# Two-layer adaptive block with attention and experts: the start, the first head and the change of batch put in another order

## The diff under test

Five things are put in another order, and one is added.

- Start: x of the second group is loaded ahead of the first head's Q and K weights; three of its four tiles have their statistics taken ahead of the first modulation columns, and only one chunk of the first group is transposed ahead of these columns instead of three.
- The fourth group's statistics stand earlier on VectorE, and its normalisation goes from ScalarE to GpSimd.
- The gate rows go to memory, come back, and the first output weights are loaded ahead of both stores of h1, and their scaling moves from the middle of the first head to its end.
- At the change of batch, slot H has its own order (PLACE[2]): the output tiles stand between the V, Q and K projections instead of behind them. Statistics, stores and loads of acc go by pairs of tiles instead of groups of four, inside the slot; the last pair's statistics and both groups' variances are taken in slot H + 1.
- Fourteen 128x128 products of the identity with itself stand ahead of the first modulation row; nothing reads them.

```diff
@@ -212,20 +212,25 @@
 
         PLACE = [{name: k for k, name in enumerate(names.split())} for names in (
             "q0 z1 v0 z0 o4 o5 v1 v2 v3 o6 Q1 K1 K0 o7 o0 o1 o2 o3",
-            "q0 z1 z0 o4 o5 o6 Q1 K1 K0 o7 o0 o1 o2 o3")]
+            "q0 z1 z0 o4 o5 o6 Q1 K1 K0 o7 o0 o1 o2 o3",
+            "q0 z1 v0 z0 o4 o5 v1 o6 v2 o7 v3 o0 Q1 o1 K1 K0 o2 o3")]
+
+        CHANGE = 2
+
+        PAIRS = [4, 6, 0, 2]
 
         ROUND = [{name: k for k, name in enumerate([n for n in place if n[0] != "o"])} for place in PLACE]
         K0, K1, Q1, Q0 = range(4)
 
         def first_of(U, par):
-            return 16 * U + 2 * par + 3
+            return 16 * U + 2 * (par % 2) + 3
 
         def bank_of(par, name):
-            return ps_x[(2 * par + 3 + PLACE[par][name]) % 4][:, :]
+            return ps_x[(2 * (par % 2) + 3 + PLACE[par][name]) % 4][:, :]
 
 
         def rounded_before(U, par):
-            return 8 * U + (3 if par else 1)
+            return 8 * U + (3 if par == 1 else 1)
 
         SLOT_31 = first_of(ATT - 1, 1)
         OUT_31 = ["q0", "z1", "z0"] + [f"o{t}" for t in (4, 5, 6, 7, 0, 1, 2, 3)]
...
@@ -415,8 +421,8 @@
             sp.dma_start(x_sb[:, 0], tiles(x_in, 0)).then_inc(x_loaded[0], 16)
             load_mod(0, wmod_a[:, 0])
             load_mod(1, wmod_a[:, 1])
+            sp.dma_start(x_sb[:, 1], tiles(x_in, 1)).then_inc(x_loaded[1], 16)
             load_head(wqk_raw[:, :, :, :].rearrange("p k c n -> p (k c n)"), 0, 0, wqk_loaded, 2)
-            sp.dma_start(x_sb[:, 1], tiles(x_in, 1)).then_inc(x_loaded[1], 16)
             sp.dma_start(x_b1[:, 0], tiles(x_in, NG)).then_inc(x_loaded[NG], 16)
             load_wv(0, 0)
             sp.dma_start(x_b1[:, 1], tiles(x_in, NG + 1)).then_inc(x_loaded[NG + 1], 16)
@@ -437,13 +443,13 @@
                     sp.dma_start(h1_dram[part, :, :, g * W:(g + 1) * W], h[:, :, g * W:(g + 1) * W].bitcast(F32)) \
                       .then_inc(h1_stored, 16)
 
-            store_h1(0)
             sp.wait_ge(bank_emptied, GATES + 1)
             sp.dma_start(rows_dram.rearrange("v b (c p) -> (v b c) p", p=P), gate_T[:, :]).then_inc(rows_stored, 16)
-            store_h1(1)
             sp.wait_ge(rows_stored, 16)
             sp.dma_start(ga_row[:, :], rows_dram[0, 0:1, :].to_broadcast([P, D])).then_inc(ga_loaded, 16)
             load_head(wo_raw[:, :], 0, 3, wo_loaded)
+            store_h1(0)
+            store_h1(1)
             load_wv(1, 2)
             load_qk(2, 2)
             sp.wait_ge(bank_filled, ROW_4 + 1)
@@ -474,17 +480,39 @@
                 sp.wait_ge(wo_scaled, H)
                 sp.dma_start(ga_row[:, :], rows_dram[0, 1:2, :].to_broadcast([P, D])).then_inc(ga_loaded, 16)
 
-            slot(H, 2, 0, (H // 2 + 1, 2), between=gate_b1)
-            sp.wait_ge(bank_emptied, first_of(H, 0) + PLACE[0]["o7"] + 1)
-            sp.dma_start(tiles(x2_dram, 1), acc[:, TPG:QT, :]).then_inc(x2_stored[1], 16)
-            sp.wait_ge(bank_emptied, first_of(H, 0) + PLACE[0]["o3"] + 1)
-            sp.dma_start(tiles(x2_dram, 0), acc[:, 0:TPG, :]).then_inc(x2_stored[0], 16)
+            def store_x2(k):
+
+                t = PAIRS[k]
+                sp.wait_ge(bank_emptied, first_of(H, CHANGE) + PLACE[CHANGE][f"o{t + 1}"] + 1)
+                sp.dma_start(x2_dram[0, t * P:(t + 2) * P, :].rearrange("(t p) d -> p t d", p=P), acc[:, t:t + 2, :]) \
+                  .then_inc(x2_stored[k], 16)
+
+            def load_x_b1(k):
+
+                t = PAIRS[k]
+                sp.wait_ge(x2_stored[k], 16)
+                sp.wait_ge(ln_stat, TPG * TG + 2 * k + 2)
+                sp.dma_start(acc[:, t:t + 2, :], x_in[1, t * P:(t + 2) * P, :].rearrange("(t p) d -> p t d", p=P)) \
+                  .then_inc(x_b1_loaded[k], 16)
+
+            load_wo(H, 0)
+            load_wv(H // 2 + 1, 2)
+            gate_b1()
+            move_probs(H, 1)
+            store_x2(0)
+            move_probs(H, 0, before_last=lambda: sp.wait_ge(wqk_split, H + 2))
+            load_qk(H + 2, 2, waited=True)
+            store_x2(1)
+            load_x_b1(0)
+            store_x2(2)
+            load_x_b1(1)
             load_wo(H + 1, 1)
-            for k in range(2):
-                sp.wait_ge(x2_stored[1 - k], 16)
-                sp.wait_ge(ln_stat, TPG * (TG + k + 1))
-                sp.dma_start(acc[:, TPG * (1 - k):TPG * (2 - k), :], tiles(x_in, NG + 1 - k)).then_inc(x_b1_loaded[1 - k], 16)
-            slot(H + 1, 3)
+            store_x2(3)
+            load_x_b1(2)
+            move_probs(H + 1, 1)
+            load_x_b1(3)
+            move_probs(H + 1, 0, before_last=lambda: sp.wait_ge(wqk_split, H + 3))
+            load_qk(H + 3, 3, waited=True)
             with sp.Fori(0, TURNS) as it:
                 slot(SECOND_LOOP + 2 * it, 2 * it + 4, 2 * it + 2, (H // 2 + it + 2, 2 * it + 4))
                 slot(SECOND_LOOP + 2 * it + 1, 2 * it + 5, 2 * it + 3)
...
@@ -617,6 +645,10 @@
             for g in range(NG):
                 for j in range(1, TPG):
                     nc.gpsimd.memset(turned[g][:, :, TPG * g + j, 0:j, :], 0.0).then_inc(turned_zeroed, 1)
+            pool.wait_ge(ln_shift, TG)
+            for t in range(TPG):
+                nc.gpsimd.tensor_scalar(x_b1[:, 1, t], x_b1[:, 1, t], rstd[:, TG - 1, t:t + 1], shift[:, TG - 1, t:t + 1],
+                                        ALU.mult, ALU.add).then_inc(x3_ready, 1)
             for g in range(NG):
                 for dc in range(DC):
                     pool.wait_ge(h1_hi_done, DC * g + dc + 1)
@@ -624,8 +656,8 @@
                     nc.gpsimd.tensor_tensor(lo, lo.bitcast(F32), h1_hi[:, dc, g * W:(g + 1) * W].bitcast(F32),
                                             ALU.subtract).then_inc(h1_lo_done, 1)
             split_qk(1, FIRST_K0 + 1)
+            split_wv(1, V_3 + 1)
             split_wo(0, None)
-            split_wv(1, V_3 + 1)
             split_probs(0, 1)
             slot(1, 1)
             with pool.Fori(0, TURNS) as it:
...
@@ -838,12 +870,11 @@
             start_affine(1, (3,))
             start_proj(FIRST_Q0, Q0)
             layer_norm_apply(2, x_b1[:, 0], x_b1[:, 0])
+            start_proj(FIRST_Q1, Q1)
             layer_norm_sd(3)
-            start_proj(FIRST_Q1, Q1)
             start_affine(2, (0, 1, 2))
             start_hi(2, (0, 1, 2))
             start_affine(2, (3,))
-            layer_norm_apply(3, x_b1[:, 1], x_b1[:, 1])
             start_hi(2, (3,))
             start_proj(FIRST_K1, K1)
             start_affine(3, (0,))
...
@@ -985,15 +1016,20 @@
             dve.wait_ge(ident_0, 1)
             v.tensor_tensor(sc_cols[:, :, 0:B], sc[:, :, :], cT[:, :, :], ALU.mult).then_inc(silu_step, 1)
 
-            def layer_norm_stats(G, src):
-
-                for t in range(TPG):
+            def tile_stats(G, src, tiles_of):
+                for t in tiles_of:
                     v.bn_stats(st[:, G, t], src[:, t]).then_inc(ln_stat, 1)
+
+            def group_var(G):
                 for t in range(TPG):
                     dve.wait_ge(ln_stat, TPG * G + t + 1)
                     v.bn_aggr(mv[:, G, t], st[:, G, t]).then_inc(ln_agg, 1)
                 dve.wait_ge(ln_agg, TPG * (G + 1))
                 v.tensor_scalar_add(sd[:, G], mv[:, G, :, 1], EPS).then_inc(ln_var, 1)
+
+            def layer_norm_stats(G, src):
+                tile_stats(G, src, range(TPG))
+                group_var(G)
 
             def layer_norm_rstd(G):
                 dve.wait_ge(ln_sd, G + 1)
...
@@ -1126,17 +1161,24 @@
                 def out(t):
                     name = f"o{t}"
                     place = PLACE[par][name] if has_next else OUT_31.index(name)
-                    add_out(U - 1, 1 - par, t, at + place, ps_x[(2 * par + 3 + place) % 4][:, :])
+                    out_ready(t)
+                    add_out(U - 1, 1 - par % 2, t, at + place, ps_x[(2 * (par % 2) + 3 + place) % 4][:, :])
 
                 def proj(name, k):
                     proj_rest(at + PLACE[par][name], rounded(name), k, bank_of(par, name))
 
                 def z(g):
-                    z_rest(U - 1, 1 - par, rounded(f"z{g}"), g, bank_of(par, f"z{g}"))
+                    z_rest(U - 1, 1 - par % 2, rounded(f"z{g}"), g, bank_of(par, f"z{g}"))
 
                 def values(k):
-                    if par == 0:
+                    if par != 1:
                         v_rest(rounded(f"v{k}"), k, bank_of(par, f"v{k}"))
+
+                def finished(k):
+
+                    t = PAIRS[k]
+                    dve.wait_ge(bank_emptied, at + PLACE[par][f"o{t + 1}"] + 1)
+                    tile_stats(TG + k // 2, acc[:, t - t % TPG:t - t % TPG + TPG], (t % TPG, t % TPG + 1))
 
                 M(7)
                 M(6)
...
@@ -1161,6 +1202,25 @@
                 M(1)
                 M(0)
                 scale_wo(U, b)
+                if par == CHANGE:
+                    out(6)
+                    values(2)
+                    T(1)
+                    T(0)
```

(106 more changed lines are left out.)

## The program it belongs to

```python
x = L0_attn_x                                    # (2, 1024, 512) fp32
mod = (_silu(L0_c) @ L0_wmod).reshape(2, 6, 1, -1)
sa, ca, ga, sb, cb, gb = (mod[:, k] for k in range(6))
ga = (2 * (ga >= 0) - 1) * jnp.maximum(jnp.abs(ga), 0.25)
gb = (2 * (gb >= 0) - 1) * jnp.maximum(jnp.abs(gb), 0.25)
h = _layernorm(x, axis=-1) * (1 + ca) + sa
x = x + ga * _L0_attn_ref(h, W_K, W_Q, W_V, W_O)     # 16 heads of 128, causal
h = _layernorm(x, axis=-1) * (1 + cb) + sb
x = x + gb * _L0_ffn_ref(h, ...)                     # 8 experts of 256, 6 routed and 2 shared
return x
```

## The kernel as it stood

| | before |
|---|---|
| median of 3 runs | 1749.11 us (1748.72 to 1749.36) |
| the profiled execution's own time | 1742.31 us |
| its span in the profile | 1740.5 us |
| PE (TensorE) busy | 1683.4 us, 97% |
| PEld (weight loads) busy | 1431.1 us, 82% |
| DVE (VectorE) busy | 1051.9 us, 60% |
| ACT (ScalarE) busy | 669.6 us, 38% |
| POOL (GpSimd) busy | 772.6 us, 44% |

### One profiled run, no edit

One profiled execution on the slowest core, in us unless ns is written; L12 is line 12 of the kernel. 1 busy time (PEld: TensorE's weight loads), 2 busy tenths in 40 slices (PEclk: granted clock), 3 DMA queues, 4 the chain that ended last, 5 costly groups with the idle time before them and its releaser, 6 DMA issues.

```text
span 1740.5 us, 25932 instructions
## 1 busy us (share of the span) xinstructions
PE 1683.4 (97%) x8577; PEld 1431.1 (82%) x8577; DVE 1051.9 (60%) x1801; ACT 669.6 (38%) x1333; POOL 772.6 (44%) x562
## 2 busy tenths in 40 slices
PE   6899999999999998999999999998899999999998
PEld 4678888888888887888888888886567888888886
DVE  6466676767766767667676776766663333333335
ACT  5554444544444444454454444446421111111111
POOL 2465555754556554565565555737430220220200
PEclk8999999999999999999999999998999999999999
DMA  7654455435444756444544454446100010000002
GB/s 278 212 123 115 116 126 127 119 97 142 113 125 109 216 138 189 126 113 108 140 108 116 121 125 124 109 106 203 50 37 1 37 37 0 36 36 0 0 0 96
DMA packets 82226, 181.71 MB, mean 104 GB/s; under 512 B 18897, under 2 KB 18921, under 8 KB 81406
## 3 DMA queue, kind: packets, MB, share of 16 engines
q1 hardware_dynamic: 82174, 181.04, 38.1%
HBM read 69.81 MB, written 10.50 MB: 46 GB/s over the span
## 4 chain that ended last, share of the span: by engine, by line
PE 89%; DVE 4%; DMA 2%; ACT 2%; SPq 1%; issue 1%; POOL 0%; DVEq 0%; ACTq 0%
PE ps_x L1473 20%; PE ps_x L1475 20%; PE ps_x L1474 20%; PE ps_s L1545 11%; PE ps_s L1473 6%; PE ps_s L1475 6%; PE ps_s L1474 6%; SPq L396 1%; DVE st L991 1%; DMA wmod_a<-w_mod 1%; DVE acc L1108 1%; DMA rows_scratch<-gate_T 0%; DMA wo_raw<-w_attn 0%; DMA pT_lo<-turned 0%; PE ps_s L1508 0%
## 5 line engine op out<-in xcount | busy, mean ns | idle before, releaser
L601 POOL TENSOR_TENSOR pT_lo<-pT_lo,pT_hi 128x512 fp32r<-128x512 f32 (+2 forms) x320 | 368.1, 1188 | 305.8 <-ACT pT_hi L760 305.8
L754 ACT ACTIVATE probs<-ps_s,nmax 128x1024 f32<-128x1024 f32 (+7 forms) x256 | 189.7, 741 | 351.1 <-DVE nmax L1084 347.1
L1094 DVE STREAM_TRANSPOSE turned<-probs 128x1024 f32<-128x1024 f32 (+7 forms) x256 | 191.3, 762 | 21.6 <-ACT probs L754 20.8
L1473 PE MATMUL ps_x<-hT_hi,wqk_hi 128*128 128x512 f32 x512 | 200.3, 391 | 1.2 <-DVE acc L1108 1.2
L1475 PE MATMUL ps_x<-hT_hi,wqk_lo 128*128 128x512 f32 x512 | 199.4, 389 | 0.0
L1474 PE MATMUL ps_x<-hT_lo,wqk_hi 128*128 128x512 f32 x512 | 199.3, 389 | 0.0
L1084 DVE TENSOR_REDUCE nmax<-ps_s 128x1 f32<-128x1024 f32 (+7 forms) x256 | 194.0, 758 | 8.7
L1108 DVE SCALAR_TENSOR_TENSOR acc<-ps_x,rinv,acc 128x512 f32<-128x512 f32 x256 | 177.4, 735 | 0.4 <-PE ps_x L1475 0.4
L760 ACT ACTIVATE pT_hi<-pT_lo 128x512 fp32r<-128x512 f32 (+2 forms) x320 | 159.6, 577 | 42.8 <-DMA pT_lo<-turned 42.6
L1296 DVE SCALAR_TENSOR_TENSOR hid<-ps_s,bgu,hid 128x512 f32<-128x512 f32 x48 | 36.0, 751 | 223.2 <-PE ps_s L1475 223.2
L563 POOL TENSOR_TENSOR w_gd_hi<-wf_land,ones 128x2048 fp32r<-128x2048 f32 x7 | 25.2, 3603 | 306.8 <-PE ps_x L1475 306.4
(11 more groups left out here) (180 smaller groups left out, 3999.0 us busy)
## 6 DMA issues: line engine op xcount, KB each, us to landing
pT_lo<-turned SPq DMA_DIRECT2D x512, 128.0 KB, 2.4
pT_lo<-turned SPq DMA_DIRECT2D x512, 64.0 KB, 2.0
wqk_raw<-w_attn SPq DMA_DIRECT2D x32, 512.0 KB, 3.7
wf_land<-w_routed SPq DMA_DIRECT2D x6, 1538.0 KB
wv_raw<-w_attn SPq DMA_DIRECT2D x16, 512.0 KB, 4.5
wo_raw<-w_attn SPq DMA_DIRECT2D x32, 256.0 KB, 3.2
wmod_b<-w_mod SPq DMA_DIRECT2D x4, 1024.0 KB, 9.6
acc<-x_in SPq DMA_DIRECT2D x4, 1024.0 KB, 8.3
```

What stands on the lines that cost most here:

```text
L601: nc.gpsimd.tensor_tensor(p_part(pT_lo, g, part), p_part(pT_lo, g, part).bitcast(F32), p_part(pT_hi, g, part).bitcast(F32), ALU.subtract). ...
L754: nc_act.activation(probs_tile(i).rearrange("p (a n) -> p a n", n=n), score_tile(i), ACT.Exp, bias=nmax[:, i:i + 1], accum_out=rsum[:, par ...
L1094: v.transpose(turned[g][:, :, 0:i + 1, i % TPG, :].rearrange("p c j i -> p j c i"), probs_tile(i).rearrange("p (j c k) -> p j c k", c=4, k ...
L1473: mm(out, stat[0], mov[0], start=first, stop=False)
```

## A guess before measuring

The prediction took TensorE (97% busy) to bound the kernel. Gains of 8.4 us (first head), 7.1 us (change of batch) and 2.5 us (start) sum to 18 us: 1749.1 - 18 = 1731.1 us, range 1724 to 1741 us.

## Timing with the edit

Faster: a run takes 0.92% less time than it did.

| | before | after |
|---|---|---|
| median of 4 runs | 1749.23 us (1748.72 to 1749.51) | 1732.71 us (1730.29 to 1736.61) |
| ratio | | 0.9908, 95% interval 0.9888 to 0.9928 |
| the profiled execution's own time | 1742.31 us | 1731.35 us |
| its span | 1740.5 us | 1729.6 us |
| PE busy | 1683.4 us | 1688.1 us |

The change makes the kernel 16.5 us faster by the medians, where 18 us were forecast. The two profiled executions lie only 10.9 us apart; the part on why says what that is.

A forecast was written before the change was run, and what follows sets the result against it.

The forecast's parts named there:

- the step on the first head: First head: TensorE's whole 6.65 us gap goes, plus 1.8 us of slow clock after it; together 8.4 us.
- the step on the start: Start: second group's normalised rows come 3.5 us sooner, fourth group's statistics give back about 1 us; net 2.5 us gained.
- Change of batch: Around slot 17: statistics spread by pairs remove TensorE's waits of 1.18 and 4.66 us and slow clock, but for 0.5: 7.1 us.
- the slow clock: Change of batch: after the waits TensorE ran 3.6 us at a granted clock of 0.50, counted as 1.8 us.
- the whole gap goes: First head: with the scaling at the head's end, nothing else asks for VectorE before slot 1, so TensorE's 6.65 us go.
- its way to the other side: Slots 17 and 0: pairs' stores and moved h1 stores delay probability moves, TensorE waits over 20 us, about 1753 us; slower 0.02.
- The other half of that way: Slot 17: SyncE's waits for the pairs' stores block its queue ahead of the moves of that slot's probabilities.
- the copies of the gate rows: Start: the fourth group's statistics now stand ahead of these copies and give back about 1 us.
- The fourteen unused products: Start: these end before the first modulation weights land and cost nothing.

## Afterwards

### Why the prediction held in sum and missed in two steps

The forecast was 1731 us, 18 us less than before, from three gains: 8.4 us in the first head, 7.1 us at the change of batch, 2.5 us at the start. Measured were 1732.71 us, from 1749.23. The main cause is shown: two stretches in which TensorE stood idle because VectorE was held up are gone. The ruler is the start of the one operation of each slot in which VectorE takes the row maxima of the widest scores ("row maximum"; a slot is one head of one batch element, 0 to 31). By it the change of batch gave 7.9 us, and the first head 8.0 us before slot 1 gave 2.9 back; the start, which should have given 2.5, took 2.3. That is 10.7 us, not 18: the step on the first head left out 3 us and the step on the start had the wrong sign. That the medians still lie 16.5 us apart is in part luck, as told below.

**Change of batch: right, 7.9 us for 7.1.** The forecast was that statistics of four tiles at a time on VectorE delayed the next slot's row maxima, so that TensorE waited 4.66 and 1.18 us and then ran 3.6 us at half the clock. The timeline before has these statistics in two blocks, the second right ahead of the row maximum of slot 17:

```profile
655.54 2.47 DVE L991 BATCH_NORM_STATS2 st<-acc 128x6 f32<-128x512 f32 x4
...
662.60 2.47 DVE L991 BATCH_NORM_STATS2 st<-acc 128x6 f32<-128x512 f32 x4
...
665.84 1.23 DVE L1084 TENSOR_REDUCE nmax<-ps_s 128x1 f32<-128x1024 f32 x1
```

With the statistics by pairs between the projections, the row maximum follows the last sum at once:

```profile
654.11 1.28 DVE L1021 BATCH_NORM_STATS2 st<-acc 128x6 f32<-128x512 f32 x2
655.30 1.39 DVE L1144 SCALAR_TENSOR_TENSOR acc<-ps_x,rinv,acc 128x512 f32<-128x512 f32 x2
656.61 0.28 DVE L1118 TENSOR_TENSOR ps_s<-ps_s,causal 128x128 f32<-128x128 f32 x1
656.93 1.22 DVE L1120 TENSOR_REDUCE nmax<-ps_s 128x1 f32<-128x1024 f32 x1
```

The only gap left is 0.46 us, and the granted clock stays at 1.00. With this part of the change alone, slot 16 to 19 took 112.31 us instead of 120.21, and the ratio of the times was 0.9957 (0.9942 to 0.9972). The sum was 0.8 us too small, mostly since it counted the slow clock over one window of 3.6 us; it lasted on into the next, 4 us at a mean of 0.86, which is another 0.6 us:

```profile
672.00:676.00 4.00, 4.00 (x18) 3.31 (x18) 0.94 (x1) 0.99 (x2) 3.92 (x5) 0.86 0.77 295
```

**First head: the gap went as forecast, but part of it came back as another wait.** The gap was TensorE's 6.65 us while VectorE waited 8.89 us to scale the output weights, whose load was late. The forecast was that with the scaling at the head's end the whole gap would go, with no term for a wait behind it. From slot 0 to slot 1 the row maxima lie 26.66 us apart instead of 34.68, 8.0 us less for 8.4 forecast. That the edits of the first head did this is shown by two kernels that share the old start and the new change of batch: with the first head as before 35.69 us, with the new one 26.68. These edits load the weights sooner and scale them later at once, and no run parts the two. The load, issued at 56.06 us, landed within 4.1 us, and VectorE would have come to the old place of the scaling at 61.9 us, so the sooner load may have been enough.

But TensorE then waited 6.68 us in slot 1 for exponentials, and a stretch of 10 us had a mean clock of 0.66. ScalarE could not take these exponentials, because ahead of them in its order stand the hi parts of the high half of head 0's probabilities (the upper four tiles of rows). The DMAs that move this half were issued from 72.03 us on instead of 78.17, and yet ScalarE could start on it only at 91.29 us, where it started at 91.5 before. The last of them landed at 91.2 us, 6 us after its issue. What stood ahead in the queue: from 56 us on it carried 0.25 MB of output weights, 4 MB of h1, 1 MB of V, Q and K weights and 2 MB of acc, and the high half's moves behind them took a median of 8.1 us to land, not 3.9. With only the acc loads put behind these moves, ScalarE started at 84.66 us instead of 91.29, the clock there stayed at 1.00, and slot 2 began 4.6 us sooner (median 1728.94 us, ratio 0.9877, 0.9861 to 0.9894). So the step that failed is "the whole gap goes": nothing was set down for the moves, which now had to be ready 5.7 us sooner (slot 1's row maximum stands at 86.06 us, not 91.77) and were not. The forecast did name, as its way to the other side, that the moved stores of h1 would hold back slot 0's moves, for 20 us. The moves were held back, at 3 us net, but the run shows the 2 MB loads of acc as what had to go from ahead of them; the stores of h1 stood where the change puts them in that run too. The other half of that way, the stores of pairs blocking the moves of slot 17, did not come: TensorE's one wait there is the 0.46 us.

**Start: wrong sign in the traces.** The forecast was that ScalarE would have the modulation columns sooner, as fewer transposes and statistics stand ahead of them, and TensorE the second group's rows 3.5 us sooner. ScalarE had the columns at 20.89 us instead of 19.56, and TensorE the rows at 26.11 instead of 25.75. Before:

```profile
13.64 1.90 POOL L563 TENSOR_TENSOR wqk_hi<-wqk_raw,ones 128x1024 fp32r<-128x1024 f32 x1 [10.62 <-DMA wqk_raw<-w_attn]
...
16.81 2.29 PE L1498 MATMUL ps_x<-add_parts,mod_rows 128*128 128x2 f32 x16
...
19.36 0.17 DVE L1036 TENSOR_SCALAR mod_cols<-mod_cols 128x8 f32<-128x8 f32 x1
```

After:

```profile
15.32 3.54 PE L1557 MATMUL ps_x<-add_parts,mod_rows 128*128 128x2 f32 x16
16.50 1.89 POOL L591 TENSOR_TENSOR wqk_hi<-wqk_raw,ones 128x1024 fp32r<-128x1024 f32 x1 [13.50 <-DMA wqk_raw<-w_attn]
18.48 2.36 POOL L603 TENSOR_TENSOR wqk_lo<-wqk_raw,wqk_hi 128x1024 fp32r<-128x1024 f32 x1
...
18.90 0.17 DVE L1069 COPY mod_cols<-ps_x 128x16 f32<-128x16 f32 x1 [1.86 <-PE ps_x L1557]
```

Two things took the gain. First, the sixteen small products that make the columns start 1.5 us sooner, with fewer transposes ahead of them, but take 3.54 us instead of 2.29, so they end only 0.24 us sooner. All four traces with this order have 3.54 or 3.55 us; four with the old order have 1.84, 2.22, 2.29 and 3.41. Second, the columns' last operation on VectorE, 128x8 elements, took 1.75 us instead of 0.17, until GpSimd's split of the first Q and K weights ended at 20.84 us. That split came 2.9 us later, since their load had been put behind a megabyte of x.

With this one load put back, the operation took 0.17 us and slot 0's row maximum came at 56.86 us instead of 59.40 (57.09 before): by the traces all of the loss, though the time, 1734.64 us, shows no gain from it. This fits the Trainium skill's page "SBUF — State Buffer", section "Who interferes with whom": VectorE and GpSimd share a pair of ports, and an instruction of VectorE in one of its two-port modes, for which a tensor_scalar can qualify, waits until a GpSimd instruction that holds the pair has ended. By that rule the wait ends with GpSimd's instruction, and the trace agrees: 20.86 and 20.84 us. Not every operation of VectorE is held: the copy out of PSUM just ahead, at 18.90 us beside the same instruction of GpSimd, took 0.17 us.

Even with the load put back the start does not give its 2.5 us, but 0.2: the second group's rows come at 23.57 us, 2.2 us sooner and not 3.5, and the copies of the gate rows behind the fourth group's statistics cost 1.69 us and not 1 (in the kernel after, where all is later, 0.34). What the start is worth in the time stays open: with all of it put back the kernel took 1734.79 us, more and not less than the 1732.71 with it, within the spread of executions. The fourth group's normalisation on GpSimd was not changed by itself.

**The fourteen unused products: right, they cost nothing.** Without them the median was 1732.62 us and slot 0's row maximum 59.35 us for 59.40.

**From 10.9 us in the traces to 16.5 us in the medians.** The parts that the change touches account for 10.7 us. The kernel before was profiled in a short execution: in later runs, unchanged, it took 1741.5 to 1751.7 us, and the four executions behind the 16.5 us all took 1748.7 us or more. A second trace of it was 6.5 us longer, 2.2 us by slot 2 and 4 us in the expert part that nobody touched, where two windows of 40 us had a granted clock of 0.92 and 0.91 instead of 0.96 and 1.00. There TensorE waits 2.8 us in each trace; then the clock was at half for 3.4 us in the first and for 13.7 us in the second, with TensorE busy all the while.

The length of this stretch sorts all eight traces, whatever was edited. In three, the kernel after among them, it was 3.4 us, and the time behind slot 31's row maximum 579.4 to 580.8 us; in five it was 13.7 us or more, and that time 583.7 to 584.9 us. So both kernels were traced in a short execution, and the 10.7 us compare like with like, while the medians mix short and long ones. The kernel after ran from 1730.29 to 1736.61 us, it seems for this reason, but its long executions were not traced. Without the unused products, and otherwise the same, its median of 1732.62 us was 13.5 us below the 1746.09 us of the kernel before on that occasion. So the gain lies between 11 and 17 us, and these runs do not fix it closer.

What decides how long the clock stays down stays open. The Trainium skill's page "TensorE: Matmul & The Clock Gate", section "What's actually happening", says that the activity is watched in a free-running window, so that the same kernel warms up differently from run to run. The traces agree in that the sixteen small products took from 1.84 to 3.41 us in the one old start; no run here controls it.

### What to carry to other kernels

When a gap on the bounding engine is closed, follow the transfers that must be ready at the new, earlier point, and order the queue by first use: here 2 MB that VectorE first added to at 109.87 us, 26 us after it had landed, stood ahead of the moves that were wanted next. A load moved back moves its consumer too, and a 2.4 us instruction of GpSimd held a tiny one of VectorE that a whole chain waited for, so look at what GpSimd runs just when such an operation is due. For gains under 1%, compare the same marker in both traces stage by stage, and take a second trace of the kernel before: here it was 6.5 us longer, where the whole change is worth 11 to 17.

### What was not expected of the hardware

- A TENSOR_SCALAR of 128x8 elements on VectorE took 0.17 us alone and 1.75 us beside a GpSimd TENSOR_TENSOR that ended 0.02 us before it; in an execution with the old start, 1.87 us beside another, which ended 0.03 us before it.
- After one and the same wait of TensorE of 2.8 us, the granted clock was down for 3.4 us in some executions and for 13.7 us in others, with TensorE busy throughout.
- The granted clock near 1.00 in a kernel's first stretch does not mean full speed. Without the fourteen unused products the window from 14.2 to 20 us shows 1.00, with them 0.50, yet the sixteen small products of the first modulation columns took 3.54 us in both. The durations tell more than the column there.

```profile
14.20:20.00 5.80, 5.80 (x31) 5.48 (x28) 3.69 (x6) 0.00 (x0) 3.47 (x2) 1.00 1.04 390
```

```profile
14.20:20.00 5.80, 5.80 (x30) 5.43 (x27) 3.62 (x6) 0.00 (x0) 3.42 (x2) 0.50 1.04 389
```

The first is the window without the unused products, the second that of the kernel after.
